# A three-layer decoder on one core: rotation moved to one engine, row maxima reordered, keys from early loads

## The diff under test

- The context, Wk and Wv of layer 2 are loaded during layer 1 into buffers that layer 2 uses later for other things. The sharpening and the mean are applied to the context (192 channels) before the key product, and not to the keys behind it. Keys and values go through one ring of 8 banks, five value pieces first, then 16 half heads, then five value pieces; Wout is loaded behind item 21.
- Layer 3's first rotation is wholly on VectorE, in four quarters: three up front, the fourth after the first transposed tiles.
- In layer 3's first phase the early row maxima go without projections between them, and in the later ones each pair has a product with a weighted sum or a projection beside it. The second part of the head operands and the first maxima are sent ahead of the next batch's x.
- Some of layer 3's buffers lie where layer 2's probabilities and Wout were.

```diff
...
     return order
-def layer1(nc, io, x_next):
+def context_tiles(early):
+    flat = early["prob"].rearrange("p n j -> p (n j)")
+    ctxT, Wv, ctxS = (flat[0:KP2, lo:lo + KT2 * n].rearrange("p (k n) -> p k n", k=KT2)
+                      for lo, n in ((0, J), (KT2 * J, INNER), (KT2 * (J + INNER), J)))
+    Wk = early["Wout"].rearrange("p h e -> p (h e)")[0:KP2, :].rearrange("p (k n) -> p k n", k=KT2)
+    return ctxT, Wk, Wv, ctxS
+def layer1(nc, io, x_next, early):
     with Scope(nc, "keep1") as keep:
...
                     load_xn(1)
+                    ctxT, Wk, Wv, _ = context_tiles(early)
+                    for dst, name in ((ctxT, "ctxT"), (Wk, "Wk2"), (Wv, "Wv2")):
+                        sp.dma_start(dst, io[name].rearrange("(k p) d -> p k d", p=KP2)).then_inc(ctx_in, 16)
                     for b in range(B):
...
             s.clear()
-def keys_and_values2(nc, io, w, x_prev):
+KV_RING = 8
+HALF_HEADS = 2 * H2
+def keys_and_values2(nc, io, w, x_prev, early):
     Wq, K, V, Wout = w["Wq"], w["K"], w["V"], w["Wout"]
+    ctxT, Wk, Wv, ctxS = context_tiles(early)
     with Scope(nc, "keys2") as s:
-        ctxT = s.sb("ctxT", [KP2, KT2, J])
-        Wk = s.sb("Wk", [KP2, KT2, INNER])
-        Wv = s.sb("Wv", [KP2, KT2, INNER])
         Wqf = s.sb("Wqf", [P, CT, INNER])
-        kf = s.sb("kf", [P, 2, J])
-        ksum = s.sb("ksum", [P, H2])
-        kb = s.sb("kb", [P, H2])
-        psK = [s.ps(f"psK{i}", [P, 2, 512]) for i in range(2)]
-        psV = [s.ps(f"psV{i}", [P, 512]) for i in range(2)]
-        c_in, v_in, q_in, w_in, consts = s.sem("c_in"), s.sem("v_in"), s.sem("q_in"), s.sem("w_in"), s.sem("consts")
-        k_ps, k_sum, kb_done, k_done = s.sem("k_ps"), s.sem("k_sum"), s.sem("kb_done"), s.sem("k_done")
-        q_hi, v_ps, v_hi, v_lo = s.sem("q_hi"), s.sem("v_ps"), s.sem("v_hi"), s.sem("v_lo")
+        total, bias = s.sb("total", [KP2, KT2]), s.sb("bias", [KP2, KT2])
+        ring = [s.ps(f"ring{i}", [P, 512]) for i in range(KV_RING)]
+        q_in, w_in, Wout_in, consts = s.sem("q_in"), s.sem("w_in"), s.sem("Wout_in"), s.sem("consts")
+        total_done, bias_done, ctxS_done = s.sem("total_done"), s.sem("bias_done"), s.sem("ctxS_done")
+        kv_ps, kv_hi, kv_lo, q_hi = s.sem("kv_ps"), s.sem("kv_hi"), s.sem("kv_lo"), s.sem("q_hi")
         pieces = [(j, min(P, J - j * P), n) for j in range(JT) for n in range(INNER // 512)]
+        HEAD = len(pieces) // 2
+        items = len(pieces) + HALF_HEADS
+        def piece(i):
+            return pieces[i] if i < HEAD else pieces[i - HALF_HEADS] if i >= HEAD + HALF_HEADS else None
+        def target(i, part):
+            if piece(i):
+                j, rows, n = piece(i)
+                return V[part][0:rows, j, n * 512:(n + 1) * 512], ring[i % KV_RING][0:rows, :]
+            h, a = divmod(i - HEAD, 2)
+            return K[part][:, h, a * JH:(a + 1) * JH], ring[i % KV_RING][:, 0:JH]
         with nc.Block(no_gpsimd_drain=True) as block:
...
             def _(sp):
-                sp.dma_start(ctxT[:, :, :], io["ctxT"].rearrange("(k p) j -> p k j", p=KP2)).then_inc(c_in, 16)
-                sp.dma_start(Wk[:, :, :], io["Wk2"].rearrange("(k p) d -> p k d", p=KP2)).then_inc(c_in, 16)
-                sp.dma_start(Wv[:, :, :], io["Wv2"].rearrange("(k p) d -> p k d", p=KP2)).then_inc(v_in, 16)
                 sp.dma_start(Wqf[:, :, :], io["Wq2"].rearrange("(k p) d -> p k d", p=P)).then_inc(q_in, 16)
-                sp.dma_start(Wout[:, :, :], io["Wout"].rearrange("(h p) e -> p h e", p=P)).then_inc(w_in, 16)
-                sp.dma_start(w["bout"][:, :], io["bout"].partition_broadcast(P)).then_inc(w_in, 16)
                 sp.dma_start(w["xs"][:, :, :], x_prev[0:T, :].rearrange("(n p) c -> p n c", p=P)).then_inc(w_in, 16)
                 sp.dma_start(w["ident"][:, :], io["ident"]).then_inc(w_in, 16)
-                sp.wait_ge(w_in, 64)
+                sp.dma_start(w["bout"][:, :], io["bout"].partition_broadcast(P)).then_inc(w_in, 16)
+                sp.wait_ge(kv_ps, HEAD + HALF_HEADS)
+                sp.dma_start(Wout[:, :, :], io["Wout"].rearrange("(h p) e -> p h e", p=P)).then_inc(Wout_in, 16)
+                sp.wait_ge(w_in, 48)
+                sp.wait_ge(Wout_in, 16)
             @block.gpsimd
...
             def _(pe):
-                pe.wait_ge(c_in, 32)
-                for h in range(H2):
-                    if h >= 2:
-                        pe.wait_ge(k_sum, h - 1)
-                    for a in range(2):
+                for i in range(items):
+                    if i >= KV_RING:
+                        pe.wait_ge(kv_lo, i - KV_RING + 1)
+                    if piece(i):
+                        j, rows, n = piece(i)
                         for k in range(KT2):
-                            last = nc.tensor.matmul(psK[h % 2][:, a, 0:JH], Wk[:, k, h * D2:(h + 1) * D2],
-                                                    ctxT[:, k, a * JH:(a + 1) * JH], start=(k == 0), stop=(k == KT2 - 1))
-                    last.then_inc(k_ps, 1)
-                pe.wait_ge(v_in, 16)
-                for i, (j, rows, n) in enumerate(pieces):
-                    if i >= 2:
-                        pe.wait_ge(v_lo, i - 1)
-                    for k in range(KT2):
-                        last = nc.tensor.matmul(psV[i % 2][0:rows, :], ctxT[:, k, j * P:j * P + rows],
-                                                Wv[:, k, n * 512:(n + 1) * 512], start=(k == 0), stop=(k == KT2 - 1))
-                    last.then_inc(v_ps, 1)
+                            last = nc.tensor.matmul(ring[i % KV_RING][0:rows, :], ctxT[:, k, j * P:j * P + rows],
+                                                    Wv[:, k, n * 512:(n + 1) * 512], start=(k == 0), stop=(k == KT2 - 1))
+                    else:
+                        h, a = divmod(i - HEAD, 2)
+                        pe.wait_ge(ctxS_done, KT2)
+                        for k in range(KT2):
+                            last = nc.tensor.matmul(ring[i % KV_RING][:, 0:JH], Wk[:, k, h * D2:(h + 1) * D2],
+                                                    ctxS[:, k, a * JH:(a + 1) * JH], start=(k == 0), stop=(k == KT2 - 1))
+                    last.then_inc(kv_ps, 1)
             @block.scalar
             def _(act):
-                for h in range(H2):
-                    act.wait_ge(k_ps, h + 1)
-                    if h >= 2:
-                        act.wait_ge(k_done, 3 * (h - 1))
-                    nc.scalar.activation(kf[:, h % 2, :].rearrange("p (a w) -> p a w", a=2), psK[h % 2][:, :, 0:JH],
-                                         ACT.Copy, accum_out=ksum[:, h:h + 1]).then_inc(k_sum, 1)
-                act.wait_ge(q_in, 16)
-                nc.scalar.activation(Wq[0][:, :, :], Wqf[:, :, :], ACT.Copy).then_inc(q_hi, 1)
-                for i, (j, rows, n) in enumerate(pieces):
-                    act.wait_ge(v_ps, i + 1)
-                    nc.scalar.activation(V[0][0:rows, j, n * 512:(n + 1) * 512], psV[i % 2][0:rows, :], ACT.Copy).then_inc(v_hi, 1)
+                for i in range(items):
+                    if i == HEAD + H2:
+                        act.wait_ge(q_in, 16)
+                        nc.scalar.activation(Wq[0][:, :, :], Wqf[:, :, :], ACT.Copy).then_inc(q_hi, 1)
+                    act.wait_ge(kv_ps, i + 1)
+                    hi, ps = target(i, 0)
+                    nc.scalar.activation(hi, ps, ACT.Copy).then_inc(kv_hi, 1)
             @block.vector
             def _(dve):
-                for h in range(H2):
-                    dve.wait_ge(k_sum, h + 1)
-                    nc.vector.tensor_scalar(kb[:, h:h + 1], ksum[:, h:h + 1], (1.0 - SHARPEN) * SCALE2 / J, None,
-                                            ALU.mult).then_inc(kb_done, 1)
-                    dve.wait_ge(kb_done, h + 1)
-                    nc.vector.tensor_scalar(kf[:, h % 2, :], kf[:, h % 2, :], SHARPEN * SCALE2, kb[:, h:h + 1],
-                                            ALU.mult, ALU.add).then_inc(k_done, 1)
-                    dve.wait_ge(k_done, 3 * h + 1)
-                    nc.vector.tensor_copy(K[0][:, h, :], kf[:, h % 2, :]).then_inc(k_done, 1)
-                    dve.wait_ge(k_done, 3 * h + 2)
-                    nc.vector.tensor_tensor(K[1][:, h, :], kf[:, h % 2, :], K[0][:, h, :].bitcast(F32),
-                                            ALU.subtract).then_inc(k_done, 1)
-                dve.wait_ge(q_hi, 1)
-                nc.vector.tensor_tensor(Wq[1][:, :, :], Wqf[:, :, :], Wq[0][:, :, :].bitcast(F32), ALU.subtract)
-                for i, (j, rows, n) in enumerate(pieces):
-                    dve.wait_ge(v_hi, i + 1)
-                    nc.vector.tensor_tensor(V[1][0:rows, j, n * 512:(n + 1) * 512], psV[i % 2][0:rows, :],
-                                            V[0][0:rows, j, n * 512:(n + 1) * 512].bitcast(F32), ALU.subtract).then_inc(v_lo, 1)
+                nc.vector.tensor_reduce(total[:, :], ctxT[:, :, :], X, ALU.add).then_inc(total_done, 1)
```

(100 more changed lines are left out.)

## The computation

```python
# layer 1: causal self-attention, one head of 256
x = _layernorm(x + _L0_attn_ref(x, ...))
# layer 2: cross-attention, 8 heads of 128, over all 4*154 = 616 context rows of 192 channels
kh = heads(einsum('bmc,ci->bmi', context, Wk)); vh = heads(einsum('bmc,ci->bmi', context, Wv))
sim = einsum('hid,hjd->hij', qh, kh) * 128 ** -0.5
mean = sim.mean(-1, keepdims=True)
sim = (sim - mean) * 1.5 + mean
out = einsum('hij,hjd->hid', softmax(sim), vh);  x = _layernorm(x + out @ Wout + bout)
# layer 3: rotary attention, 16 heads of 16, causal, then 8 experts with the top 2 chosen
q_in = k_in = _apply_rope(x.reshape(B, S, 16, 16), sin, cos).reshape(B, S, 256)
q = q_in @ Wq.T + bq;  k = k_in @ Wk.T + bk;  v = x @ Wv.T + bv
ctx = softmax(causal(q @ k.T * 0.25)) @ v
x1 = _layer_norm(x + ctx @ out_proj_w.T + out_proj_b, ln1_w, ln1_b)
x = _layernorm(x + _layer_norm(x1 + moe(x1), ln2_w, ln2_b))
```

## The kernel as it stood

| what | value |
|---|---|
| profiled execution, time and span | 2242.52 us, 2240.7 us |
| TensorE, VectorE, ScalarE, GpSimd busy | 1982.8, 1428.2, 1173.7, 359.4 us |
| granted TensorE clock, mean | 0.927 |
| layer 1's last store issued | 288.71 us |
| layer 2's loads begin | 294.36 us |
| ScalarE begins to evict the last value piece | 343.00 us |
| layer 2's last store issued | 1147.90 us |
| layer 3's rotation begins on VectorE | 1153.50 us |
| granted clock in 1173.4 to 1190, 1220 to 1240, 1300 to 1320 us | 0.90, 0.65, 0.91 |

### One profiled run, no edit

The page is one execution under the profiler, slowest core; times in us unless marked ns, Lnnn a source line. Parts: engine busy times, 40 slices in busy tenths (PEclk is TensorE's granted clock), DMA queues, the critical chain, the costliest instruction groups (busy, mean ns, idle before and its releaser), DMA issues. The chain is left out here.

```text
span 2240.7 us, 36337 instructions
## 1 busy us (share of the span) xinstructions
PE 1982.8 (88%) x13216; PEld 1477.1 (66%) x13216; DVE 1428.2 (64%) x3106; ACT 1173.7 (52%) x2121; POOL 359.4 (16%) x453
## 2 busy tenths in 40 slices
PE   8899968999999999999957888888888988639996
PEld 6788836888888888888844344444444444326775
DVE  1577645767677676767754465666676667327786
ACT  0344426868677786867722255555555545522331
POOL 0222200000000000000032012032030020114554
PEclk9899979999999999999977598999999979869998
DMA  4102030000000000000013212221321212030110
GB/s 146 57 21 75 20 116 10 10 1 20 1 20 20 1 20 1 11 1 10 29 44 73 53 30 43 45 67 30 53 34 31 48 30 49 11 128 29 57 39 28
DMA packets 69838, 84.54 MB, mean 38 GB/s; under 512 B 15432, under 2 KB 60448, under 8 KB 69408
## 3 DMA queue, kind: packets, MB, share of 16 engines
q1 hardware_dynamic: 68336, 81.29, 14.7%
q10 hardware_dynamic: 1328, 0.92, 0.2%
HBM read 39.97 MB, written 16.78 MB: 25 GB/s over the span
## 5 line engine op out<-in xcount | busy, mean ns | idle before, releaser
L1844 DVE TENSOR_REDUCE soft_mx<-soft_bank 128x1 f32<-128x512 f32 (+3 forms) x640 | 377.6, 632 | 141.5 <-PE soft_bank L1550 82.4
L1711 ACT ACTIVATE soft_pT<-soft_psS 128x1024 f32<-128x1024 f32 (+3 forms) x384 | 292.9, 812 | 193.0 <-PE soft_psS L1581 144.3
L1067 DVE TENSOR_TENSOR attn_pT<-attn_ring,attn_pT 128x512 fp32r<-128x512 f32 (+1 forms) x320 | 218.7, 684 | 134.2 <-ACT attn_pT L988 134.1
L988 ACT ACTIVATE attn_pT<-attn_ring 128x512 fp32r<-128x512 f32 (+1 forms) x320 | 194.0, 606 | 136.2 <-PE attn_ring L936 69.1
L1045 DVE TENSOR_REDUCE attn_nmax<-attn_psS 128x1 f32<-128x616 f32 x256 | 203.7, 796 | 53.9 <-PE attn_psS L83 52.1
L1540 PE MATMUL soft_bank<-keep_ks,soft_qs 48*128 48x512 f32 (+3 forms) x768 | 166.3, 453 | 64.9 <-DVE soft_mx L1844 61.9
L978 ACT ACTIVATE attn_prob<-attn_prob,attn_rinv 128x616 f32<-128x616 f32 x256 | 203.7, 831 | 0.0
L969 ACT ACTIVATE attn_prob<-attn_psS,attn_nmax 128x616 f32<-128x616 f32 x256 | 200.0, 785 | 3.9 <-DVE attn_nmax L1045 3.4
L1540 PEld LDWEIGHTS soft_bank<-keep_ks,soft_qs 48*128 48x128 f32 x768 | 77.6, 203 | 176.5 <-DVE soft_mx L1844 132.6
L936 PE MATMUL attn_ring<-share_ident,attn_prob 128*128 128x128 f32 (+1 forms) x1280 | 191.2, 272 | 1.0 <-DVE attn_pT L1067 0.6
L1595 PE MATMUL soft_psO<-soft_pT,keep_V 128*32 128x512 f32 (+3 forms) x1536 | 186.9, 562 | 0.0
(11 more groups left out here) (308 smaller groups left out, 4255.3 us busy)
## 6 DMA issues: line engine op xcount, KB each, us to landing
soft_qs<-soft_qk SPq DMA_DIRECT2D x180, 64.0 KB, 2.4
keep_ks<-soft_qk SPq DMA_DIRECT2D x180, 64.0 KB, 2.4
x_layer<-attn_xn SPq DMA_DIRECT2D x12, 512.0 KB, 2.9
fold_x_all<-in_x SPq DMA_DIRECT2D x4, 1024.0 KB, 13.2
keep_xT<-in_xT SPq DMA_DIRECT2D x4, 1024.0 KB, 6.5
keep_x<-x_attended SPq DMA_DIRECT2D x4, 1024.0 KB, 5.5
keep_xn<-x_layer SPq DMA_DIRECT2D x4, 1024.0 KB, 6.7
out<-moe_acc SPq DMA_DIRECT2D x16, 256.0 KB, 2.1
```

Of the source, the lines that this page charges most:

```text
L988: nc.scalar.activation(pT[0][0:rows, g % PT_RING, :], ring[at["p", u, j] % RING][0:rows, :], ACT.Copy).then_inc(p_hi, 1)
L1067: nc.vector.tensor_tensor(pT[1][0:rows, g % PT_RING, :], ring[at["p", u, j] % RING][0:rows, :], pT[0][0:rows, g % PT_RING, :].bitcast(F32) ...
L1711: nc.scalar.activation(pT[:, (2 * u + z) % 4, :, 0:wd], psS[z][:, :, 0:wd], ACT.Exp, scale=SCALE3).then_inc(exp_done, 1)
L1844: nc.vector.tensor_reduce(heads, bank[at[name] % RING3][:, 0:len(zs) * wd].rearrange("p (z w) -> p z w", w=wd), X, ALU.max).then_inc(dve_r ...
```

## Timing with the edit

The kernel now needs 0.87% less time.

| what | before | after |
|---|---|---|
| median, 11 runs each | 2245.79 us | 2227.77 us |
| range | 2238.25 to 2258.81 us | 2211.68 to 2237.0 us |
| ratio after / before | | 0.9913, 95% interval 0.9887 to 0.9939 |
| profiled execution, span | 2240.7 us | 2226.0 us |

The medians differ by 2245.79 - 2227.77 = 18.0 us. The forecast was 2225.5 us with 2214 to 2235.

What follows compares the result with a forecast made beforehand. Two short stages between long ones were taken to bound the kernel by waits, not throughput. Terms 10.5 + 5.5 + 4 = 20 us gave 2245.7 - 20 = 2225.7; predicted 2225.5 us, range 2214 to 2235 us.

Steps and rivals of the forecast that it cites:

- Layer 2's keys and values: Start of layer 2: with inputs resident, eight banks and folded bias, TensorE runs nearly unbroken for 37.8 us; about 10.5 us less.
- What lies behind that stage: Layer 2's attention: it still starts 2.8 us after the last value product, at 335.2 where it was 345.75.
- Layer 3's first rotation: Start of layer 3: four quarters of about 2.1 us on VectorE alone bring the first projection near 1161.5; 5.5 us less.
- The early loads under layer 1: Layer 1: it has room for the load of context and weights moved there from layer 2; no cost counted.
- The order of the later row maxima: Layer 3's first phase, at half clock: full-height products between 48-row ones and maxima shipped earlier remove some waits; 3 to 4 us.
- The way to a slower kernel that was named: Layer 3's first phase: half clock kept through a further 50 us costs 27 us against 16 gained, about 2257 us; slower 0.03.

## Looking back

### Why the prediction was right, and which of its steps were not

The kernel went from 2245.79 to 2227.77 us, medians of 11 runs each, ratio 0.9913 with an interval of 0.9887 to 0.9939. The main cause is the two seams between long stages, where TensorE stood waiting: the start of layer 2 (11.5 us less, of which 1.1 us are lost again just behind it) and the start of layer 3 (6.1 us less), together 16.5 us by the traces, beside 18.0 us between the medians (13.7 to 25.4 us by the interval of the ratio). The forecast of 2225.5 us summed 10.5 us for the first, 5.5 us for the second and 4 us for the new order of products; the last is the term that the whole times do not show, so that the sum came within 2.3 us is in part luck.

Whole times of one kernel spread by over 25 us with the granted clock of the run. A straight line of time against mean clock, fitted to 77 runs with one slope for all kernels (1.6 us for each 0.001 of clock), compares the kernels at equal clock. By this estimate the kernel before is 16.2 us above the changed one, the kernel with the keys stage put back alone 10.3 us, the one with half of the rotation on GpSimd 4.6 us, and the one with the old order 3.8 us, each 1.4 to 1.8 us either way. The runs on one chip alone, if the parts add up, give 9.0, 3.3 and 2.6 us. Either way the keys stage is the largest part.

**Layer 2's keys and values: right, 1 us too small.** The forecast took the seam as a load wait of 7.3 us, two-bank waits and a tail around 37.8 us of products. (It calls the load that moves a second one; there is only this one.) The products ran for 37.2 us without a gap, 16.8 us for the keys where the forecast had 19.8 and 20.8 for the values where it had 18.0: the low clock of the stage's start now falls on the first value products, and the stage took 39.9 us for 51.4. With this stage alone put back as it was it took 51.3 us, and the kernel 2234.2 us, ratio to the kernel before 0.997 (0.9931 to 1.0009). With the new ring but the loads at the start of the stage it took 47.0 us: 7.1 us of the gain are the early loads, 4.4 us the rest, that is the eight banks, the order of the pieces and the bias folded into the context, which weren't tried apart.

**What lies behind that stage: missed, small.** The forecast let attention begin as before. It took 808.8 to 809.1 us in all six traces with the new keys stage and 807.8 and 807.9 in the two with the old one. TensorE's first twelve score products ran at 0.46 us each in the changed kernel and at 0.30 us before, where the clock was already full. Why it rises later there wasn't tried.

**Layer 3's first rotation: right, 0.6 us too small.** The forecast read VectorE's 2.71 us for a sum of 0.69 us as GpSimd's doing. With the second half of the rotation given back to GpSimd, the first projection came 13.4 us behind the start of the rotation again; with all of it on VectorE it came 7.3 us behind in each of six traces, though VectorE then does three quarters ahead of that projection and not two. VectorE's product took 0.69 us beside a GpSimd fill, and 2.83 us when issued 0.28 us behind a GpSimd product of 2.57 us, ending 0.54 us after it. This fits the two engines taking turns. The Trainium skill (SBUF — State Buffer, Who interferes with whom) has this as a rule: a VectorE instruction with two SBUF inputs contends with a GpSimd instruction that reads SBUF and not with one that only writes it, the contention is an exclusive lock, and the order of issue decides who waits. The traces agree: 2.83 us beside GpSimd's product, 0.69 us beside its fill, and VectorE, which issued second, ended second.

**The early loads under layer 1: there is room, a likelier late clock not excluded.** The forecast said that layer 1 has room for them. The first trace seemed to deny it, with layer 1 at 224.7 us for 222.0, and so did four traces more, in which the length went with the presence of the loads. A second trace of the same code had 222.1 us with the loads in place, and with the loads moved by 25 us it was 224.7, with the low clock at the start standing well ahead of the loads. The difference is the granted clock: 0.71 and 0.83 in two stretches of 10 us of the one execution, 0.83 and 1.00 in the other. Four of five traces with early loads had the longer layer 1 and none of three without, so whether they make it likelier stays open.

**The order of the later row maxima: the step that the whole time doesn't bear out.** The forecast gave it 4 us, from fewer waits, added to the whole time. The first row maxima do come 3 us earlier (32.8 to 33.8 us behind the first projection in six traces with the new order, 36.1 and 36.7 in two with the old one). But the end of the first round (ScalarE's first eviction of a finished weighted sum) is 75.4 to 79.5 us away from that projection with the new order, against 79.3 and 79.9, and the 79.5 came from the same code as a 75.7. With the old order put back alone the kernel took 2219.1 us, ratio 0.9921 (0.9886 to 0.9956), where the changed kernel has 0.9913. From the first projection to the expert stage the two traces with the old order took 808.6 and 794.7 us, the six with the new one 798.3 to 811.9. What was left out is that TensorE's clock in that phase is not fixed at half: the stretch between the first two merges of row maxima took 50.2 us with a granted clock of 0.54 in the changed kernel, and 40.1 us with 0.82 in the variant with the old order, for nearly as many products. The order alone doesn't decide it, as the new order with late loads took 38.9 us with 0.83 and the kernel before, with the old order, 51.3 us with 0.53. The estimates at equal clock, 3.8 and 2.6 us, are near the forecast's 3 to 4, but the runs with the old order had the higher clock (mean 0.934 for 0.928) and so were no slower. Whether that clock comes with the order, and so whether the order is worth anything in the mean, stays open.

**The way to a slower kernel that was named**, half clock spread over more of layer 3, is real as a mechanism and not shown as a cost of the change: layer 3 from the end of its first round to the experts took 715 to 736 us in eight traces, 728.7 us in the kernel before and 732.9 and 729.3 us in two executions of the changed one. The sum behind its price doesn't come out either: half of the 50 us that 50 us of work gains at half clock is 25 us, not 27.

### What to carry to other kernels

At a seam between stages look for the first instruction of the busiest engine and what released it: a load there is paid in full (7.1 us here), and a buffer that is dead until later in the next stage can take it one stage earlier. Work split over VectorE and GpSimd to halve it can take longer than on VectorE alone when both read SBUF (13.4 us for 7.3 here); compare the duration of one instruction with and without the other engine at work. When a kernel has phases at half TensorE clock, judge a reorder of a few us by stage lengths in several traces of the same code, because whole times of one code spread by more than the effect; and compare the runs of two kernels at equal granted clock too, as well as by their medians.

### What the runs showed of the hardware that was not expected

- One code on one chip: 29 runs of the kernel before lay between 2220.2 and 2253.7 us, a spread of 33.5 us or 1.5%. The time goes with the run's mean granted clock, from 0.922 at 2253.7 us to 0.941 at 2220.2. In the traces of all kernels here the stages ahead of layer 3's first round repeat within 0.5 us where they hold the same code, but for layer 1's 2.6 us, and the swing lies behind them: 38.9 to 51.3 us, at a clock of 0.83 to 0.53, for one stretch of layer 3 alone.
- A busy TensorE can stay at the low level of 1.2 GHz: in the kernel before, 1260 to 1280 us, it was busy for 17.38 of 20 us at a granted clock of 0.50.
- In layer 1, whose first load was issued at 71.85 us in one execution and at 71.92 us in another of the same code, the clock rose to full at about 77.7 us in the one and at about 75.8 us in the other. The Trainium skill (TensorE: Matmul & The Clock Gate, What's actually happening) says that the number of matmuls at the low clock varies between runs of the same kernel; these two traces agree, with 32 products ended in the first 10 us of the one and 37 in the other.
